# A transformer block on one core: loads of the values ahead of a store, and the scaling by the softmax sum moved from GpSimd to ScalarE's copy

## The chip, the cores and the metric

The kernel runs on one core of a Trainium2 chip. The metric is the device time of one execution in microseconds (us), the median of several runs. Before the change it is 2833.38 us, the median of three runs between 2829.54 and 2840.37 us.

## The reference, cut to what matters

One block of a vision transformer works on 48 x 48 = 2304 tokens of 768 channels, with 12 heads of 64 channels. All inputs and outputs are 32-bit floats.

```python
xn = layernorm(x, ln1_g, ln1_b)
q, k, v = split(xn @ qkv_w + qkv_b)               # 12 heads, 2304 tokens, 64 channels
attn = einsum('bqc,bkc->bqk', q * scale, k)
attn = attn + rel_h[..., :, None] + rel_w[..., None, :]    # one term per key row, one per key column
attn = softmax(attn)
out = einsum('bqk,bkc->bqc', attn, v)
x = x + (out @ proj_w + proj_b)
h = gelu(layernorm(x, ln2_g, ln2_b) @ mlp_w1 + mlp_b1)
return x + (h @ mlp_w2 + mlp_b2)
```

## The kernel before, in words

The kernel has four phases: queries, keys and values (`phase_qkv`), attention (`phase_attention`, L633), the output projection, and the two layers of the MLP. The change lies in the attention alone. To keep precision, every factor is split into a high and a low part, and a product is the sum of three matmuls.

**Groups and steps.** A head's 2304 queries are cut into NCH = 6 groups of 384, so there are 72 groups `g`, with `gi` the number of the group within its head `h`. Each engine runs its own program over `g` (74 turns, two of them to empty the pipeline) and over nine steps `s` in each, and engines meet at semaphores. In step `s` of turn `g` TensorE computes scores for 128 queries and 768 keys of group `g` (L803). VectorE adds the position terms, which GpSimd has prepared (L784, L794), and takes a row minimum (L897). ScalarE's exponential (L958) comes three steps behind. Eleven steps behind, TensorE transposes a piece of the exponentials into PSUM (L839), ScalarE copies its high part out (L939) and VectorE subtracts to get the low part (L908). Thirteen steps behind, TensorE multiplies with the values (L818). So the first product with a head's values is made in step 4 of the turn after the head's first group, the last third of the values is first needed in step 1 of the turn behind that, and the last product of the previous head is made in step 3 of turn `g = 6h + 1`, where it is counted in `multiplied`.

**The end of a group.** At step 3 ScalarE copies the finished output to SBUF (`oT`, L948). In steps 5 to 7 TensorE turns it back, and so adds the two parts in which the rows come, into two halves that lie in PSUM beside the transposed exponentials (`fold`, L829). ScalarE copies these to `halves` (L943), one 128x128 copy per step. VectorE's subtraction of the same step waits for that copy (L907). At the end of step 8 GpSimd adds both halves (L773) and multiplies by the reciprocal of the softmax sums (L775, `weigh`); VectorE has made the reciprocal (L921) one turn earlier. The result `o` is stored by SP (L728).

**SP's queue.** SP runs the loads and stores of the attention in the order in which `head` (L730) writes them down. In turn `gi` of a head it loads the queries and six pieces of position terms of the next group (`load_group`, L703). Then it stores the group two before (`store`, L723), and that waits for GpSimd's multiply (`normed`). Behind the store come, in the first turn of a head, two thirds of the head's values (`load_values`, L717), in the second turn the last third and the keys of the next head (L711). A third of the values is loaded into the one buffer `values` (L645), so it waits until the previous head's last group has been multiplied with that third (`multiplied`, L719). TensorE waits for each third (`v_in`, L863) ahead of the scores of the same step.

Of the kernel before, what the change touches and what calls it, by code (L numbers as in the profile page):

```python
# [14 lines left out]
P = 128  # L15
# [4 lines left out]
HD = C // NH  # L20
# [3 lines left out]
CH = 384  # L24
NCH = TOK // CH
# [8 lines left out]
ALU = mybir.AluOpType  # L34
ACT = mybir.ActivationFunctionType
# [6 lines left out]
def wait(eng, sem, value):  # L42

    if isinstance(value, int) and value <= 0:
        return
    eng.wait_ge(sem, value)
# [555 lines left out]
def load_queries(sp, scr, front, gi, h):  # L602

    p = gi % 2
    for half in range(2):
        sp.dma_start(front["queries"][p][half * HD:(half + 1) * HD, :, :].bitcast(F32),
                     scr["qk"][0, :, ds(h * HD, HD), gi * CH:(gi + 1) * CH].rearrange("a p t -> p a t"))\
            .then_inc(front["q_in"][p], 16)
# [24 lines left out]
def phase_attention(nc, io, con, scr, front, nxt):  # L633
# [8 lines left out]
    with ExitStack() as ctx:  # L642
        n_ = Names(nc, ctx)
# [10 lines left out]
        rinv = [n_.sb(f"rinv{i}", [P, 3]) for i in range(2)]  # L654
        oT = [n_.sb(f"oT{i}", [P, 2, CH]) for i in range(2)]
        halves = n_.sb("halves", [P, 2, 3, HD])
        o = [n_.sb(f"o{i}", [P, 3, HD]) for i in range(2)]
# [7 lines left out]
        def turn_banks(g, s):  # L665
            return turn_ps[(g + s + 1) % 2]
# [5 lines left out]
        biased, lowered, exped = n_.sem("at_biased"), n_.sem("at_lowered"), n_.sem("at_exped")  # L672
        turned, hi_done, lo_done = n_.sem("at_turned"), n_.sem("at_hi_done"), n_.sem("at_lo_done")
        multiplied, oT_done, folded = n_.sem("at_multiplied"), n_.sem("at_oT_done"), n_.sem("at_folded")
        inverted, halved, summed, normed = (n_.sem(f"at_{s}") for s in ("inverted", "halved", "summed", "normed"))
        rows_in = n_.sem("at_rows_in")
        o_out = [n_.sem(f"at_o_out{i}") for i in range(2)]

# [17 lines left out]
        def none(g):  # L696
            return isinstance(g, int) and not 0 <= g < GROUPS

        with nc.Block() as block:

            @block.sync
            def _(sp):
                def load_group(g, gi, h):  # L703
                    if isinstance(g, int) and g >= GROUPS:
                        return
                    wait(sp, scored[1], 9 * (g - 1))
                    wait(sp, biased, 9 * (g - 1))
                    load_queries(sp, scr, front, gi, h)
                    load_terms(sp, scr, front, gi, h)

                def load_keys(h):  # L711
                    wait(sp, scored[1], 9 * NCH * (h - 1))
                    slot = (h % 2) * TOK
                    for i in range(4):
                        load_key_part(sp, scr, front, slot, h, i, k_in)

                def load_values(h, j):  # L717

                    wait(sp, multiplied, 9 * (NCH * h - 1) + 3 * (j + 1) if not isinstance(h, int) or h else 0)  # L719
                    src = scr["v"][j * 6 * P:(j + 1) * 6 * P, ds(h, 1), :, :].rearrange("(t p) h a d -> p (t h) (a d)", p=P)  # L720
                    sp.dma_start(values[:, j * 6:(j + 1) * 6, :].bitcast(F32), src).then_inc(v_in[j], 16)

                def store(g, gi, h):  # L723
                    if none(g):
                        return
                    sp.wait_ge(normed, g + 1)
                    dst = scr["o"][gi * CH:(gi + 1) * CH, ds(h * HD, HD)].rearrange("(a p) c -> p a c", p=P)
                    sp.dma_start(dst, o[gi % 2][:, :, :]).then_inc(o_out[gi % 2], 16)  # L728

                def head(h, more=True):  # L730
                    for gi in range(NCH):
                        g = NCH * h + gi
                        if not (isinstance(g, int) and g == 0):
                            load_group(g + 1, (gi + 1) % NCH, h + (gi + 1) // NCH)
                        store(g - 2, (gi - 2) % NCH, h + (gi - 2) // NCH)
                        later = not (isinstance(h, int) and h == 0)
                        if gi == 0 and later:
                            load_values(h, 0)
                            load_values(h, 1)
                        if gi == 1 and later:  # L740
                            load_values(h, 2)
                        if gi == 1 and more:
                            load_keys(h + 1)

                load_queries(sp, scr, front, 1, 0)
                for j in range(3):
                    load_values(0, j)
                sp.dma_start(w_raw[:, :], io["w_proj"].rearrange("p k c -> p (k c)"))\
                    .then_inc(nxt["w_in"], 16)
                for dst, src in ((con["proj_bias"], "proj_b"), (con["mlp_bias2"], "mlp_b2")):  # L750
                    sp.dma_start(dst[:, :], io[src].to_broadcast([P, C])).then_inc(rows_in, 16)
                for h in range(NH):
                    head(h, more=h < NH - 1)

                for s in range(2):
                    sp.wait_ge(o_out[s], 16 * (GROUPS // 2 - 1))
                sp.wait_ge(added[1], 9 * GROUPS)
                for t in range(2):
                    sp.dma_start(nxt["o"][t][:, :], scr["o"][t * P:(t + 1) * P, :]).then_inc(nxt["o_in"][t], 16)
                store(GROUPS - 2, NCH - 2, NH - 1)  # L760
                store(GROUPS - 1, NCH - 1, NH - 1)
                for s in range(2):
                    sp.wait_ge(o_out[s], 16 * GROUPS // 2)
                sp.wait_ge(rows_in, 32)

            @block.gpsimd
            def _(pool):
                def weigh(g, p):
                    pool.wait_ge(halved, 3 * (g - 1))
                    pool.wait_ge(inverted, 2 * g - 2)  # L770
                    if not none(g - 4):
                        pool.wait_ge(o_out[p], 16 * ((g - 2) // 2))
                    pool.tensor_tensor(o[p][:, :, :], halves[:, 0, :, :], halves[:, 1, :, :], ALU.add).then_inc(summed, 1)  # L773
                    pool.wait_ge(summed, g - 1)
                    pool.tensor_tensor(o[p][:, :, :], o[p][:, :, :],  # L775
                                       rinv[p][:, :].unsqueeze(2).to_broadcast([P, 3, HD]), ALU.mult).then_inc(normed, 1)

                def step(g, p, s):
                    if not none(g):
                        add_terms(g, p, s)  # L780
                    if s == 8 and not none(g - 2):
                        weigh(g, p)

                def add_terms(g, p, s):  # L784
                    n, qt, c = 9 * g + s, s // 3, s % 3
                    if s == 0:
                        pool.wait_ge(rel_in[p], 96 * (g // 2) + 96)
                    wait(pool, added[1], n - 2)
                    cols = relg[p][:, qt, GRID:2 * GRID].rearrange("p (a w) -> p a w", w=BW).unsqueeze(2)\
                        .to_broadcast([P, 3, BH, BW])  # L790
                    for half in range(2):
                        y0 = (2 * c + half) * BH
                        rows = relg[p][:, qt, y0:y0 + BH].unsqueeze(1).unsqueeze(3).to_broadcast([P, 3, BH, BW])
                        last = pool.tensor_tensor(  # L794
                            bias[c][:, half * CH:(half + 1) * CH].rearrange("p (a h w) -> p a h w", h=BH, w=BW),
                            rows, cols, ALU.add)
                    last.then_inc(biased, 1)

                groups(pool, step)

            @block.tensor
# [87 lines left out]
            def _(v):  # L889
                def step(g, p, s):  # L890
                    n, qt, c = 9 * g + s, s // 3, s % 3
                    tile = 3 * p + qt
                    if not none(g):
                        v.wait_ge(biased, n + 1)
                        for j in range(2):
# [4 lines left out]
                                scale=1.0, scalar=HIGHEST, op0=ALU.add, op1=ALU.min,  # L900
# [15 lines left out]
                                        op=ALU.add).then_inc(inverted, 1)  # L916
                    if s == 5 and not none(g - 1):
                        v.wait_ge(inverted, 2 * g - 1)
                        if not none(g - 3):
                            v.wait_ge(normed, g - 2)  # L920
                        v.reciprocal(rinv[1 - p][:, :], total[1 - p][:, :]).then_inc(inverted, 1)  # L921
                    if isinstance(g, int) and g == GROUPS and s >= 3:

# [8 lines left out]
            def _(act):  # L932
                def step(g, p, s):
# [5 lines left out]
                        act.activation(pT_hi[u % 3][:, :, :], turn_banks(g, s)[:, :, 0:CH], ACT.Copy).then_inc(hi_done, 1)  # L939
                    if s in (5, 6, 7) and not none(g - 2):  # L940
                        act.wait_ge(folded, 3 * (g - 2) + s - 4)
                        wait(act, summed, g - 2)
                        act.activation(halves[:, :, s - 5, :], turn_banks(g, s)[:, :, CH:CH + HD], ACT.Copy).then_inc(halved, 1)  # L943
                    if s == 3 and not none(g - 2):
                        act.wait_ge(multiplied, 9 * (g - 1))
                        wait(act, folded, 3 * (g - 3))
# [13 lines left out]
                    if isinstance(g, int) and g == GROUPS and s >= 3:  # L960
# [4 lines left out]
                                       ACT.Copy).then_inc(nxt["w_split"], 1)  # L965

                groups(act, step)


# [586 lines left out]
```

## Time and profile before

| | us |
|---|---|
| median of 3 runs | 2833.38 |
| lowest, highest run | 2829.54, 2840.37 |
| profiled execution | 2839.18 |
| its span, first to last instruction | 2837.3 |
| TensorE matmuls busy in the span | 2733.0 |
| VectorE, ScalarE, GpSimd busy | 1927.4, 1555.6, 1294.0 |

The span is the time from the first to the last instruction in the profiled execution; 1.9 us of its time lie outside. The attention takes 1265 us of the span, from 480 to 1745 us. All times in the rows below count from the start of the span. A window is a stretch between two such times. The clock is what was granted to TensorE, as a share of full speed. The share of busy time is an average: what a wait costs is read from the stretch in which it lies.

### The profile page before, as it was taken

The numbers are of one execution on the slowest core, as the hardware profiler recorded it, in microseconds if no ns is written. First come the engines' busy times: TensorE is split into PE (matmuls) and PEld (weight loads), VectorE is DVE, ScalarE is ACT, GpSimd is POOL, SyncE is SP. The second block draws the span as 40 slices with busy tenths as digits, with TensorE's granted clock in tenths as the row PEclk, the third lists the DMA queues.
The fourth block names the chain that finished last, engine by engine and source line by source line (L and its number), as shares of the span: only waits on it lengthen the run. The fifth ranks groups of instructions, "written<-read, shape, count | busy, mean of one in ns | idle before, by whom it ended". The sixth has DMA issues, their size and how long they took to land. (4 is left out here: it accounts for less than half of the span.)

```text
span 2837.3 us, 71587 instructions
## 1 busy us (share of the span) xinstructions
PE 2733.0 (96%) x27108; PEld 2645.3 (93%) x27108; DVE 1927.4 (68%) x4824; ACT 1555.6 (55%) x3084; POOL 1294.0 (46%) x1611
## 2 busy tenths in 40 slices
PE   6999998999999999999999998898999999999999
PEld 6999996989989999999999998898999999999999
DVE  7732224999999999999999998674444344434443
ACT  4433323989989989999999998342121111111110
POOL 3200004888888888888888885651000001000000
PEclk9999997999999999999999999999999999999999
DMA  4558776132232232232232221785111115110101
GB/s 152 196 180 253 218 230 194 37 72 50 61 71 50 61 71 50 61 72 50 61 72 50 61 55 28 234 300 204 35 51 35 48 67 216 50 33 33 50 17 51
DMA packets 274835, 274.99 MB, mean 97 GB/s; under 512 B 98240, under 2 KB 247232, under 8 KB 274432
## 3 DMA queue, kind: packets, MB, share of 16 engines
q1 hardware_dynamic: 265232, 229.99, 28.0%
q0 software_dynamic: 9328, 41.29, 4.7%
q8 instruction: 178, 2.92, 0.4%
q14 instruction: 97, 0.79, 0.1%
HBM read 172.36 MB, written 98.87 MB: 96 GB/s over the span
## 5 line engine op out<-in xcount | busy, mean ns | idle before, releaser
L818 PE MATMUL out_ps<-pT_hi,values 64*128 64x384 f32 x2592 | 742.6, 358 | 1.3 <-issue 0.8
L794 POOL TENSOR_TENSOR pr_o<-rel 128x384 f32<-128x384 f32 x864 | 701.3, 844 | 52.2 <-POOLq L200 29.4
L818 PE MATMUL out_ps<-pT_lo,values 64*128 64x384 f32 x2592 | 690.4, 337 | 0.0
L958 ACT ACTIVATE probs<-probs,lowest 128x768 f32<-128x768 f32 x648 | 608.7, 939 | 31.9 <-DVE lowest L912 31.9
L908 DVE TENSOR_TENSOR pT_lo<-turn_ps,pT_hi 128x768 fp32r<-128x768 f32 x648 | 617.7, 953 | 2.9 <-ACT pT_hi L939 2.8
L939 ACT ACTIVATE pT_hi<-turn_ps 128x768 fp32r<-128x768 f32 x648 | 526.1, 812 | 51.0 <-PE turn_ps L839 39.1
L809 PE MATMUL score_ps<-keys,queries 64*128 64x384 f32 x1944 | 448.8, 362 | 38.1 <-DMA values<-v_parts 25.7
L897 DVE CUSTOM_DVE_ANT_0 probs<-score_ps,pr_o 128x384 f32<-128x384 f32 x864 | 453.8, 551 | 44.7 <-PE score_ps L809 33.7
L809 PE MATMUL score_ps<-keys 64*128 64x384 f32 x1944 | 441.8, 354 | 2.3 <-DVE low L897 1.0
L818 PEld LDWEIGHTS out_ps<-pT_lo,values 64*128 64x128 f32 x2592 | 423.8, 187 | 0.0
L818 PEld LDWEIGHTS out_ps<-pT_hi,values 64*128 64x128 f32 x2592 | 421.4, 187 | 1.9 <-issue 1.9
L839 PE MATMUL turn_ps<-ident,probs 64*128 64x64 f32 x7776 | 410.1, 224 | 1.8 <-DVE pT_lo L908 1.8
L839 PEld LDWEIGHTS turn_ps<-ident,probs 64*128 64x128 f32 x7776 | 372.9, 143 | 28.5 <-DVE pT_lo L908 3.8
L809 PEld LDWEIGHTS score_ps<-keys,queries 64*128 64x128 f32 x1944 | 320.9, 192 | 63.2 <-DMA values<-v_parts 27.2
L794 POOL TENSOR_TENSOR bias<-rel 128x384 f32<-128x384 f32 x432 | 354.7, 843 | 17.1 <-DVE low L897 17.0
L809 PEld LDWEIGHTS score_ps<-keys 64*128 64x128 f32 x1944 | 315.0, 187 | 25.1 <-DVE low L897 9.7
L1402 ACT ACTIVATE pr_o<-ml_h_ps,ml_b 128x384 f32<-128x384 f32 x96 | 55.8, 582 | 499.5 <-PE ml_h_ps L1220 499.5
L1323 POOL COPY ml_b<-mlp_b 128x3 f32<-128x3 f32 x16 | 5.5, 346 | 676.5 <-ACT pr_o L1402 663.8
L359 PE MATMUL qkv_ps<-xT_hi,keys 128*128 (+1 forms) x864 | 235.1, 344 | 7.4 <-DVE keys L519 6.7
L1435 DVE CAST ml_h_hi<-pr_o 128x384 fp32r<-128x384 f32 x144 | 52.2, 363 | 272.1 <-ACT pr_o L1402 272.0
L1424 DVE TENSOR_TENSOR ml_acc<-ml_acc,ml_o_ps 128x384 f32<-128x384 f32 x192 | 106.4, 554 | 192.3 <-PE ml_o_ps L1370 192.3
L897 DVE CUSTOM_DVE_ANT_0 probs<-score_ps,bias 128x384 f32<-128x384 f32 x432 | 227.9, 553 | 11.8 <-PE score_ps L809 9.8
(145 smaller groups left out, 5530.8 us busy)
## 6 DMA issues: line engine op xcount, KB each, us to landing
qk_parts<-qkv_parts SPq DMA_DIRECT2D x72, 384.0 KB, 2.8
ml_raw<-in_w_up SPq DMA_DIRECT2D x16, 1152.0 KB, 6.1
ml_raw<-in_w_down SPq DMA_DIRECT2D x16, 1152.0 KB, 5.4
rel_q<-qk_parts POOLq DMA_DIRECT2D x48, 288.0 KB, 4.6
v_parts<-qkv_parts SPq DMA_DIRECT2D x36, 384.0 KB, 3.3
queries<-qk_parts SPq DMA_DIRECT2D x72, 192.0 KB, 3.5
keys<-qk_parts SPq DMA_DIRECT2D x48, 288.0 KB, 6.2
keys<-qk_parts SPq DMA_DIRECT2D x72, 192.0 KB, 3.5
```

The lines of the kernel that those rows point to most:

```text
L359: last = pe.matmul(ps[oc][:, 0:CH], wt[:, w0:w0 + P], xt[:, k, ds(ch * CH, CH)], start=(k == 0 and q == 0), stop=(k == KC - 1 and q == 2))
L794: last = pool.tensor_tensor(bias[c][:, half * CH:(half + 1) * CH].rearrange("p (a h w) -> p a h w", h=BH, w=BW), rows, cols, ALU.add)
L809: last = pe.matmul(score_ps[:, r, 0:CH], qg[p][rows, i % 2, at], keys[rows, key:key + CH], start=(i == 0), stop=(i == 2))
L818: last = pe.matmul(out_ps[:, r, 0:CH].rearrange("p (a c) -> p a c", a=2), values[rows, kt, :], part[rows, :, j // 2 * WIDE:(j // 2 + 1) * ...
L839: last = pe.transpose(turn_banks(g, s)[:, r, at:at + HD], probs[3 * p2 + t][rows, kt * P:(kt + 1) * P], con["ident"][rows, rows])
L897: v.tensor_tensor_reduce(out=probs[tile][:, c * KEYS + j * CH:c * KEYS + (j + 1) * CH], in0=score_ps[:, j, 0:CH], in1=bias[c][:, j * CH:(j ...
L908: v.tensor_tensor(pT_lo[u % 3][:, :, :], turn_banks(g, s)[:, :, 0:CH], pT_hi[u % 3][:, :, :].bitcast(F32), ALU.subtract).then_inc(lo_done, 1)
L939: act.activation(pT_hi[u % 3][:, :, :], turn_banks(g, s)[:, :, 0:CH], ACT.Copy).then_inc(hi_done, 1)
L958: act.activation(at, at, ACT.Exp, scale=-1.0, bias=lowest[tile][:, 0:1], accum_out=sums[p2][:, qt, c:c + 1]).then_inc(exped, 1)
L1402: act.activation(y[f][:, :], h_ps[f][:, 0:CH], ACT.Gelu, bias=b1[(j // 3) % 2][:, f:f + 1]).then_inc(gelu, 1)
L1424: v.tensor_tensor(at, at, o_ps[r % 3][:, 0:CH], ALU.add).then_inc(added, 1)
L1435: v.tensor_copy(h_hi[j % 2][:, f, :], y[f][:, :]).then_inc(hi_done, 1)
```

## The change

Three things are edited, all in `phase_attention`. In SP's order, the first third of a head's values (in turn 0) and the last third (in turn 1) are issued ahead of the store of the older group; the second third stays behind it. ScalarE's copy to `halves` takes the reciprocal as a per-partition scale, one column for each 128 queries, and so waits for the reciprocal too (`inverted`). GpSimd's function, now `join`, only adds the halves, and this add counts `normed`; the semaphore `summed` is gone. VectorE's reciprocal, which overwrites the buffer of two groups before, waits for ScalarE's copies of that group (`halved`) in place of GpSimd's multiply.

```diff
--- before.py
+++ after.py
@@ -672,7 +672,7 @@
         biased, lowered, exped = n_.sem("at_biased"), n_.sem("at_lowered"), n_.sem("at_exped")
         turned, hi_done, lo_done = n_.sem("at_turned"), n_.sem("at_hi_done"), n_.sem("at_lo_done")
         multiplied, oT_done, folded = n_.sem("at_multiplied"), n_.sem("at_oT_done"), n_.sem("at_folded")
-        inverted, halved, summed, normed = (n_.sem(f"at_{s}") for s in ("inverted", "halved", "summed", "normed"))
+        inverted, halved, normed = (n_.sem(f"at_{s}") for s in ("inverted", "halved", "normed"))
         rows_in = n_.sem("at_rows_in")
         o_out = [n_.sem(f"at_o_out{i}") for i in range(2)]
 
@@ -732,13 +732,14 @@
                         g = NCH * h + gi
                         if not (isinstance(g, int) and g == 0):
                             load_group(g + 1, (gi + 1) % NCH, h + (gi + 1) // NCH)
-                        store(g - 2, (gi - 2) % NCH, h + (gi - 2) // NCH)
                         later = not (isinstance(h, int) and h == 0)
                         if gi == 0 and later:
                             load_values(h, 0)
-                            load_values(h, 1)
                         if gi == 1 and later:
                             load_values(h, 2)
+                        store(g - 2, (gi - 2) % NCH, h + (gi - 2) // NCH)
+                        if gi == 0 and later:
+                            load_values(h, 1)
                         if gi == 1 and more:
                             load_keys(h + 1)
 
@@ -765,21 +766,17 @@
 
             @block.gpsimd
             def _(pool):
-                def weigh(g, p):
+                def join(g, p):
                     pool.wait_ge(halved, 3 * (g - 1))
-                    pool.wait_ge(inverted, 2 * g - 2)
                     if not none(g - 4):
                         pool.wait_ge(o_out[p], 16 * ((g - 2) // 2))
-                    pool.tensor_tensor(o[p][:, :, :], halves[:, 0, :, :], halves[:, 1, :, :], ALU.add).then_inc(summed, 1)
-                    pool.wait_ge(summed, g - 1)
-                    pool.tensor_tensor(o[p][:, :, :], o[p][:, :, :],
-                                       rinv[p][:, :].unsqueeze(2).to_broadcast([P, 3, HD]), ALU.mult).then_inc(normed, 1)
+                    pool.tensor_tensor(o[p][:, :, :], halves[:, 0, :, :], halves[:, 1, :, :], ALU.add).then_inc(normed, 1)
 
                 def step(g, p, s):
                     if not none(g):
                         add_terms(g, p, s)
                     if s == 8 and not none(g - 2):
-                        weigh(g, p)
+                        join(g, p)
 
                 def add_terms(g, p, s):
                     n, qt, c = 9 * g + s, s // 3, s % 3
@@ -916,8 +913,7 @@
                                         op=ALU.add).then_inc(inverted, 1)
                     if s == 5 and not none(g - 1):
                         v.wait_ge(inverted, 2 * g - 1)
-                        if not none(g - 3):
-                            v.wait_ge(normed, g - 2)
+                        wait(v, halved, 3 * (g - 2))
                         v.reciprocal(rinv[1 - p][:, :], total[1 - p][:, :]).then_inc(inverted, 1)
                     if isinstance(g, int) and g == GROUPS and s >= 3:
 
@@ -939,8 +935,10 @@
                         act.activation(pT_hi[u % 3][:, :, :], turn_banks(g, s)[:, :, 0:CH], ACT.Copy).then_inc(hi_done, 1)
                     if s in (5, 6, 7) and not none(g - 2):
                         act.wait_ge(folded, 3 * (g - 2) + s - 4)
-                        wait(act, summed, g - 2)
-                        act.activation(halves[:, :, s - 5, :], turn_banks(g, s)[:, :, CH:CH + HD], ACT.Copy).then_inc(halved, 1)
+                        wait(act, normed, g - 2)
+                        act.wait_ge(inverted, 2 * g - 2)
+                        act.activation(halves[:, :, s - 5, :], turn_banks(g, s)[:, :, CH:CH + HD], ACT.Copy,
+                                       scale=rinv[p][:, s - 5:s - 4]).then_inc(halved, 1)
                     if s == 3 and not none(g - 2):
                         act.wait_ge(multiplied, 9 * (g - 1))
                         wait(act, folded, 3 * (g - 3))
```

## Rows read from the trace of the kernel before

**Rows 1.** The page's part 1: busy time and share by engine.

```profile
PE 2733.0 (96%) x27108; PEld 2645.3 (93%) x27108; DVE 1927.4 (68%) x4824; ACT 1555.6 (55%) x3084; POOL 1294.0 (46%) x1611
```

**Rows 2.** Waits of TensorE: us in total, times, longest.

```profile
PE score_ps L809 <- DMA values<-v_parts: 25.7, 11, 3.9
```

**Rows 3.** Windows with the wait; sum of eleven, sum of five.

```profile
core 0: us, PE busy (x) PEld busy (x) DVE busy (x) ACT busy (x) POOL busy (x), PEclk, DMA share, GB/s
603.02:626.32 23.30, 19.53 (x261) 18.87 (x259) 17.49 (x51) 16.29 (x33) 15.68 (x21) 0.85 0.47 97
712.92:733.08 20.16, 18.46 (x262) 17.73 (x260) 17.60 (x51) 16.36 (x33) 15.68 (x21) 0.92 0.56 112
...
928.32:947.11 18.79, 17.13 (x262) 16.30 (x260) 17.35 (x51) 16.31 (x33) 15.70 (x21) 1.00 0.58 120
...
sum 222.42, PE 196.57 PEld 187.96 DVE 191.49 ACT 179.40 POOL 172.56; mean PE 17.87 PEld 17.09 DVE 17.41 ACT 16.31 POOL 15.69
...
sum 109.19, PE 93.96 PEld 90.40 DVE 87.43 ACT 81.61 POOL 78.44; mean PE 18.79 PEld 18.08 DVE 17.49 ACT 16.32 POOL 15.69
```

**Rows 4.** Windows of two groups without the wait, columns as above.

```profile
568.39:585.69 17.30, 17.27 (x262) 16.34 (x260) 17.26 (x51) 16.25 (x33) 15.49 (x21) 1.00 0.17 40
626.32:643.64 17.32, 17.28 (x263) 16.30 (x261) 17.26 (x51) 16.25 (x33) 15.50 (x21) 1.00 0.16 39
```

**Rows 5.** Timeline of SP, 585 to 611 us: start, us, line, issues.

```profile
586.11 2.37 SPq L721 DMA_DIRECT2D values<-v_parts  x2
...
590.63 3.84 SPq L622 DMA_DIRECT2D rel<-rel_products  x6
603.02 0.38 SPq L728 DMA_DIRECT2D attention_out<-o  x1
603.44 0.49 SPq L721 DMA_DIRECT2D values<-v_parts  x1
603.98 3.53 SPq L630 DMA_DIRECT2D keys<-qk_parts  x4
```

**Rows 6.** Timeline of TensorE, 604 to 612 us.

```profile
609.55 0.69 PE L809 MATMUL score_ps<-keys,queries 64*128 64x384 f32 x1 [3.77 <-DMA values<-v_parts]
```

**Rows 7.** Window of the matmuls behind that wait, columns as above.

```profile
609.55:615.55 6.00, 6.00 (x54) 5.80 (x54) 3.25 (x10) 1.72 (x3) 1.67 (x3) 0.50 0.89 165
```

**Rows 8.** DMA issues from 603 to 610 us: KB, us to landing.

```profile
values<-v_parts SPq DMA_DIRECT2D x1, 384.0 KB, 6.1
```

**Rows 9.** All 36 issues of the values (L721).

```profile
DMA to landing us min/median/max: 3.3/4.2/6.4
```

**Rows 10.** Timeline of ScalarE, 593 to 605 us.

```profile
593.63 0.87 ACT L948 ACTIVATE oT<-out_ps 128x384 f32<-128x384 f32 x2 [0.64 <-PE out_ps L818]
...
597.62 0.29 ACT L943 ACTIVATE halves<-turn_ps 128x128 f32<-128x128 f32 x1
...
599.43 0.27 ACT L943 ACTIVATE halves<-turn_ps 128x128 f32<-128x128 f32 x1
```

**Rows 11.** ScalarE's groups by shape: busy us, mean ns, idle before.

```profile
L948 ACT ACTIVATE oT<-out_ps 128x384 f32<-128x384 f32 x144 | 62.8, 488 | 46.1 <-PE out_ps L818 46.1
L943 ACT ACTIVATE halves<-turn_ps 128x128 f32<-128x128 f32 x216 | 60.4, 280 | 1.4 <-PE turn_ps L829 1.4
...
L479 ACT ACTIVATE n_y<-n_tp,b1n,g 128x128 f32<-128x128 f32 x108 | 39.6, 466 | 0.0
...
L431 ACT ACTIVATE qk_y<-qkv_ps,qk_b 128x384 f32<-128x384 f32 x36 | 20.9, 582 | 74.8 <-PE qkv_ps L359 74.8
```

**Rows 12.** GpSimd's multiply, from the groups by line.

```profile
L775 POOL TENSOR_TENSOR o<-o,rinv 128x192 f32<-128x192 f32 x72 | 36.6, 508 | 5.7
```

**Rows 13.** Timeline of GpSimd at the end of the attention.

```profile
1769.30 0.51 POOL L775 TENSOR_TENSOR o<-o,rinv 128x192 f32<-128x192 f32 x1
```

**Rows 14.** Timeline of VectorE, 598 to 601 us.

```profile
598.26 0.95 DVE L908 TENSOR_TENSOR pT_lo<-turn_ps,pT_hi 128x768 fp32r<-128x768 f32 x1
...
599.20 0.16 DVE L921 RECIPROCAL rinv<-total 128x3 f32<-128x3 f32 x1
...
600.30 0.95 DVE L908 TENSOR_TENSOR pT_lo<-turn_ps,pT_hi 128x768 fp32r<-128x768 f32 x1
```

## The prediction

> **What bounds the kernel now.** I read the engine totals first, to learn which engine sets the time. TensorE is busy for 2733.0 of 2837.3 us [rows 1], so only time in which TensorE stands still, or runs slowly, can be won. The waits of TensorE come next. The largest that the diff touches is the wait of the score matmuls for the DMA of the values: 25.7 us in 11 pieces, the longest 3.9 us [rows 2]. Eleven is the number of heads after the first, so it is one wait per head.
>
> What such a wait costs in all is read from the windows between two issues of the store in L728, one per query group. An undisturbed group takes 17.30 to 17.32 us with TensorE busy for 17.28 and the granted clock at 1.00 [rows 4]. The eleven groups with the wait take 222.42 us together [rows 3]. Eleven undisturbed ones would take 11 x 17.32 = 190.5 us, so the wait costs 31.9 us, 2.9 per head: more than its 25.7 us of idle time. The clock column tells why. In five of the eleven windows it is 0.85 to 0.92, as in the first two lines of [rows 3]; in the other six it is 1.00, as in the third line. The five alone have a sum of their own, the last line of [rows 3]. In the window with the longest extra (23.30 - 17.32 = 6.0 us) TensorE stands still for 3.77 us, and the first score matmul behind that takes 0.69 us [rows 6]; the granted clock is 0.50 from 609.55 to 615.55 [rows 7], that is 1.2 GHz, against 2.4 GHz in undisturbed groups.
>
> The SP timeline shows why the values are late. Two thirds of a head's values are issued by 588.48 us (586.11 + 2.37), but the last third only at 603.44, right behind the store at 603.02 [rows 5]. That store waits for GpSimd's result of an older group (L726). The transfer of 603.44 took 6.1 us [rows 8], together with the four key parts issued at 603.98 [rows 5], and 603.44 + 6.1 = 609.5 is where TensorE goes on, at 609.55 [rows 6]. A load issued by 588.48 has landed by 594.9, as the slowest of all 36 took 6.4 us [rows 9]. So the wait is for the last third, and no other.
>
> **The change, part by part.**
>
> *The last third ahead of the store.* What is left in front of it is its own condition, `multiplied` at the end of the previous head's last group, and the group load ahead of it in SP's queue. ScalarE's copy in L948 waits for that same count, and starts at 593.63 [rows 10]. The group load's six `rel` DMAs end at 590.63 + 3.84 = 594.47 [rows 5]. So the last third is issued at about 594.5 and lands by 597.8 to 600.9 (3.3 to 6.4 us [rows 9]). TensorE needs it at 609.55 - 3.77 = 605.78. That leaves 4.9 to 8.0 us, more than the longest wait. The pattern repeats from head to head, and the whole 31.9 us go: the idle time, and the slow clock behind it.
>
> At this place a rule can be weighed. By rows, TensorE stands still for 109.19 - 93.96 = 15.2 us in the five windows with a lower clock, and these are 109.19 - 5 x 17.32 = 22.6 us too long [rows 3]; the clock costs some 7 us. The Trainium skill, TensorE: Matmul & The Clock Gate (What's actually happening), says that the throttled state is the default and that activity releases it, so a wait would cost more than its idle time. The trace agrees in five heads of eleven. With the idle time alone the sum is 2839.2 - 25.7 = 2813.5 us, with the windows 2807.3; I take the windows, because they are whole measured groups.
>
> *The first third ahead of the store, the second behind it.* The first was issued at 586.11 without holding anything up, and now goes earlier; the second keeps its place. Neither ended a wait of TensorE. They cost nothing: the lead of the earlier loads covers them, and without it a head would pay a wait like those of [rows 3].
>
> *What SP is moved past.* The store of the older group now stands behind one load's issue (about 0.5 us) and behind the wait for `multiplied`, which ends at 593.6, while the store's own condition came at 603.02 [rows 5]. It loses nothing, and who waits for it (GpSimd, for the output buffer, two groups later) neither. The keys behind it go 0.5 us earlier, with 384 KB less beside them.
>
> *GpSimd's multiply.* 72 instructions of 508 ns [rows 12], 36.6 us of GpSimd's time. In every undisturbed group GpSimd works 15.5 of 17.3 us [rows 4], so this is worth nothing on the path (36.6 us if GpSimd were the bound), except after the last group, where nothing is left beside it: 0.51 us [rows 13].
>
> *ScalarE's copy with a scale.* 216 copies now read a per-partition scale. The trace has no plain copy with a pointer, but near rows: 128x384 with a bias pointer takes 582 ns against 488 without, and 128x128 with two pointers 466 against 280 [rows 11]. Both give 93 to 94 ns per pointer. Bounds are 0 and 186 ns; I take 94, 20.3 us of ScalarE's time in all. On the path it lies only where VectorE waits for the copy before its subtraction (L907, L908). The first copy of a group ends at 597.62 + 0.29 = 597.91, and the subtraction starts at 598.26; the second ends at 599.70 against 600.30 [rows 10, 14]. The lead is 0.35 us or more; all three additions together are 0.28. So it costs nothing in the groups, and about 0.2 us behind the last one, where two copies follow each other.
>
> *The waits.* ScalarE's new wait for the reciprocal is met some 15 us ahead: the reciprocal of a group runs at 599.20 [rows 14], and its first copy one turn after 597.62, at about 614.9. Behind that wait stand the exponentials and the transposed copies; they are not held up. A third met wait has no row of its own; the copies with two have 1.4 us idle ahead of all 216 [rows 11], so I take 0, with 0.1 us each as the upper end. VectorE's new wait is for copies made one turn of the loop before its reciprocal, and met as early.
>
> **Sum.** 2839.2 (the profiled execution) - 31.9 - 0.5 + 0.2 = 2807.0 us. That execution lies 5.8 us above the median of 2833.4, inside the runs' 2829.5 to 2840.4. The removed extras differ from head to head (1.5 to 6.0 us in the windows shown), so the runs may well differ by just these. Then the time after is 2807; if they differ by something else, it is 2833.4 - 32.2 = 2801.2. I forecast 2807.
>
> **The rivals.**
>
> 1. *The clock's part stays*, say because the clock falls at another place, and only the idle time goes: 2813.5. Against it, undisturbed groups hold 1.00 [rows 4]. 10%.
> 2. *ScalarE becomes the bound.* In an undisturbed group it is busy for 16.25 of 17.3 us [rows 4], 1.07 us idle against 0.28 added. If that idle time were all needed elsewhere, the 20.3 us would be exposed: 2827. Against it stands VectorE's lead. 5%. The Trainium skill speaks for this rival: ScalarE: Activation LUTs (Rules for kernel authors) wants a multiply on VectorE rather than ScalarE. No run here shows the multiply on VectorE, which is busy for 17.26 of 17.3 us.
> 3. *The wait moves.* The last third lands late behind the group load's small transfers, or another load becomes the last. Eleven waits of the short kind, 1.5 us as in the third line of [rows 3], give 2807 + 16 = 2823. It needs a landing over 11 us, where 6.4 is the slowest. 4%.
> 4. *Slower, at ScalarE's copy.* If pointer and third wait together lengthen each copy by more than VectorE's lead of 0.35 us, the subtraction starts late in three steps of every group, and TensorE after it. From there each further 0.1 us costs 216 x 0.1 = 21.6 us. At 0.6 us per copy: 2807 + 54 = 2861. For it: the copy does stand ahead of VectorE's wait. Against it: the two pointer rows. 3%.
> 5. *The change doesn't do what it says*, because the wait was for another third: 2839. The landing times speak against it. 1%.
>
> **How the numbers follow.** My forecast has 77%. Something over 0.5% (14 us, about what a measurement of this kernel can tell from no change) is the bound for faster: below 2819.2. The forecast and rival 1 lie below it: 87%. Rivals 2, 3 and 5 are within: 10%. Rival 4 is slower: 3%. The range goes from just under 2801.2 (the sum from the median) to just over rival 1's 2813.5, with some us for the runs' spread on both sides: 2797 to 2817.
>
> **What would show it.** Right: no wait of TensorE for the values after the first head; SP issues the last third some 8.5 us ahead of the store instead of behind it; all groups at 17.3 us with clock 1.00; L943 at about 374 ns; GpSimd with one small instruction per group. Wrong: groups over 17.4 us throughout (ScalarE or VectorE late by the copy), or one longer group per head with a new releaser.

## The result, and the profile after

The changed kernel takes 2805.4 us, the median of four runs (2801.2 to 2808.6), against 2831.7 us for the kernel before beside it. The ratio is 0.9901, with a 95% interval of 0.9873 to 0.9928. In a second session its four runs gave 2800.6 us (2799.1 to 2805.5), ratio 0.9889 (0.9872 to 0.9906). The forecast was 2807 us, in a range of 2797 to 2817.

The first part of the page of the changed kernel answers to [rows 1]:

```profile
PE 2728.8 (97%) x27108; PEld 2639.6 (94%) x27108; DVE 1925.3 (69%) x4824; ACT 1571.1 (56%) x3084; POOL 1257.4 (45%) x1539
```

TensorE's time is hardly shorter, but its share of the span rises. GpSimd has 72 instructions and 36.6 us less, ScalarE 15.5 us more. In TensorE's waits (us in total, times, longest), the values have no row any more, where [rows 2] had the largest that the diff touches. The score matmuls keep their waits from ahead of the first head's products, 7.2 and 5.0 us in the kernel before:

```profile
PE score_ps L806 <- PEq L200: 7.7, 1, 7.7
...
PE score_ps L806 <- DVE low L894: 5.0, 10, 0.8
```

SP's timeline at the same head as in [rows 5] shows all three loads of the values:

```profile
583.88 0.37 SPq L721 DMA_DIRECT2D values<-v_parts  x1
586.42 0.38 SPq L728 DMA_DIRECT2D attention_out<-o  x1
589.32 0.37 SPq L721 DMA_DIRECT2D values<-v_parts  x1
...
591.13 3.84 SPq L622 DMA_DIRECT2D rel<-rel_products  x6
595.02 0.46 SPq L721 DMA_DIRECT2D values<-v_parts  x1
603.75 0.38 SPq L728 DMA_DIRECT2D attention_out<-o  x1
604.18 2.53 SPq L630 DMA_DIRECT2D keys<-qk_parts  x4
```

The last third now goes right behind the group load, at 595.02, 8.7 us ahead of the store that it had to follow. The windows between two stores, with the columns of [rows 3], show three groups; the second is the one that took 23.30 us:

```profile
569.09:586.42 17.33, 17.31 (x262) 16.38 (x260) 17.26 (x51) 16.48 (x33) 15.04 (x20) 1.00 0.24 60
603.75:621.09 17.34, 17.32 (x262) 16.39 (x260) 17.27 (x51) 16.49 (x33) 15.05 (x20) 1.00 0.54 107
621.09:638.42 17.33, 17.31 (x262) 16.38 (x260) 17.26 (x51) 16.48 (x33) 15.02 (x20) 1.00 0.17 39
```

Between the first store of the attention and the 69th, all groups take 17.32 to 17.34 us but for three, of 17.41 to 17.60 us, which were that long before too; the clock stays at 1.00. Between the two profiled executions, 2839.2 and 2808.6 us, the difference of 30.6 us divides so: from the first store (516.39 before, 517.10 after) to the 69th (1726.72 and 1696.18), the time falls by 31.25 us. Ahead of the first store it grows by 0.7 us, and behind the 69th it falls by less than 0.1 us.

### The profile page after: what moved, and what is told of

Same layout as the page of the kernel before. It is cut to its first block and busy times, and to the rows that moved or that the text cites. A ratio compares the mean times of both kernels' runs of the same rounds, so it can differ in the third digit from the quotient of the medians.

```text
span 2806.7 us, 71516 instructions
## 1 busy us (share of the span) xinstructions
PE 2728.8 (97%) x27108; PEld 2639.6 (94%) x27108; DVE 1925.3 (69%) x4824; ACT 1571.1 (56%) x3084; POOL 1257.4 (45%) x1539
## 5 line engine op out<-in xcount | busy, mean ns | idle before, releaser
L956 ACT ACTIVATE probs<-probs,lowest 128x768 f32<-128x768 f32 x648 | 610.1, 941 | 25.4 <-DVE lowest L909 15.5
```

Source lines behind the costliest of these rows:

```text
L956: act.activation(at, at, ACT.Exp, scale=-1.0, bias=lowest[tile][:, 0:1], accum_out=sums[p2][:, qt, c:c + 1]).then_inc(exped, 1)
```

## The experiments

**The new order of the loads alone.** GpSimd keeps its multiply. The diff to the kernel before:

```diff
-                        store(g - 2, (gi - 2) % NCH, h + (gi - 2) // NCH)
                         later = not (isinstance(h, int) and h == 0)
                         if gi == 0 and later:
                             load_values(h, 0)
-                            load_values(h, 1)
                         if gi == 1 and later:
                             load_values(h, 2)
+                        store(g - 2, (gi - 2) % NCH, h + (gi - 2) // NCH)
+                        if gi == 0 and later:
+                            load_values(h, 1)
```

> The kernel before with the new order of the loads alone; GpSimd still adds and multiplies. Theory (the late last third is the whole gain): as the changed kernel, within 1 us of it in the attention: every group 17.32 to 17.34 us, no wait of TensorE for the values after the first head, about 26 to 32 us below the kernel before (ratio 0.989 to 0.991). Rival (the multiply taken off GpSimd brings part of it): half of the gain or less, groups longer than 17.34 us.

Measured: 2804.9 us against 2833.4, ratio 0.9898 (0.9882 to 0.9914), no wait for the values, groups of 17.29 to 17.36 us but for four, of 17.38 to 17.61 us. The whole gain is in the order of the loads.

**The scale in ScalarE's copy alone,** with SP's order of before. The diff to the changed kernel:

```diff
+                        store(g - 2, (gi - 2) % NCH, h + (gi - 2) // NCH)
                         later = not (isinstance(h, int) and h == 0)
                         if gi == 0 and later:
                             load_values(h, 0)
+                            load_values(h, 1)
                         if gi == 1 and later:
                             load_values(h, 2)
-                        store(g - 2, (gi - 2) % NCH, h + (gi - 2) // NCH)
-                        if gi == 0 and later:
-                            load_values(h, 1)
```

> The kernel before in its order of loads, with the scale in ScalarE's copy and GpSimd only adding. Theory: the wait of the last third stays, 11 times, but the store ahead of it comes up to 0.6 us earlier (the multiply is gone from its path, the copy is 0.1 us longer), so each wait is about 0.5 us shorter: 11 x 0.5 = 5.5 us less idle time, and a few us of the slow clock where a wait becomes too short for it; 2 to 12 us below the kernel before (ratio 0.996 to 0.999). Rival A (GpSimd's freed time is what counts): the whole gain, ratio 0.990. Rival B (ScalarE pays for the scale): 5 to 20 us slower than before.

Measured: 2819.6 us, ratio 0.9949 (0.9935 to 0.9963), so 13.7 us faster than before, more than expected. The waits of TensorE:

```profile
PE score_ps L805 <- DMA values<-v_parts: 15.2, 11, 2.4
```

and two of the eleven windows, with their sum, columns as in [rows 3]:

```profile
599.46:617.49 18.03, 17.10 (x262) 16.26 (x260) 17.33 (x51) 16.49 (x33) 15.16 (x20) 1.00 0.59 125
704.13:724.58 20.45, 18.50 (x262) 17.71 (x260) 17.54 (x51) 16.57 (x33) 15.19 (x20) 0.92 0.56 111
...
sum 206.20, PE 190.82 PEld 181.64 DVE 191.22 ACT 181.87 POOL 167.01; mean PE 17.35 PEld 16.51 DVE 17.38 ACT 16.53 POOL 15.18
```

The eleven windows are 206.2 - 190.5 = 15.7 us too long, where [rows 3] gave 31.9: 16.2 us less. As the store no longer waits for the multiply, the last third is issued 2.82 us ahead of the point at which TensorE needs it in the first of these groups, and not 2.34 us (605.78 - 603.44). That is 0.48 us for each of eleven heads, 5.3 us: the expected part. A further 5.1 us is that the transfers themselves were shorter: from issue to TensorE's going on they take 45.9 us in eleven heads here and 51.0 us before. Why is open. The 5.7 us that are left go with the clock, which falls behind two of the waits in place of five.

So the two parts don't add up. Either takes time from the same wait; once the load is ahead of the store, the earlier store has nothing left to give.

**Only the last third, only the first third.** In one kernel the last third alone is moved ahead of the store, in the other the first third alone. The first one's diff to the kernel before:

```diff
+                        later = not (isinstance(h, int) and h == 0)
+                        if gi == 1 and later:
+                            load_values(h, 2)
                         store(g - 2, (gi - 2) % NCH, h + (gi - 2) // NCH)
-                        later = not (isinstance(h, int) and h == 0)
                         if gi == 0 and later:
                             load_values(h, 0)
                             load_values(h, 1)
-                        if gi == 1 and later:
-                            load_values(h, 2)
```

> The kernel before with only the last third of the values moved ahead of the store; the first two thirds stay behind it. Theory (TensorE waits for the last third alone): the same as with all loads in the new order, ratio 0.989 to 0.991, no wait for the values after the first head. Rival (the first third matters too): a wait of TensorE for the values stays in each head, ratio over 0.993.

> The kernel before with only the first third moved ahead of the store; the last third stays behind it. Theory: nothing changes, 11 waits for the values of 1.5 to 3.9 us, about 25 us in all, ratio 0.998 to 1.002. Rival (the first third matters): the waits get shorter, ratio under 0.996.

Measured: with the last third 2805.0 us, ratio 0.9901 (0.9886 to 0.9916), no wait for the values; with the first third 2833.7 us, ratio 1.0002 (0.9991 to 1.0012), and the wait as before:

```profile
PE score_ps L810 <- DMA values<-v_parts: 24.1, 11, 4.1
```

One moved load makes the whole gain.

**The keys a turn later.** If the transfer of the last third is slow because four key parts run beside it, then moving these should shorten the wait without an earlier issue.

```diff
-                        if gi == 1 and more:
+                        if gi == 2 and more:
                             load_keys(h + 1)
```

> The kernel before with its order of the values, but the next head's keys loaded one turn later (gi 2 in place of gi 1), so that they don't run beside the last third of the values. TensorE comes to its wait 2.3 us after that load's issue, and the shortest landing of a load of the values is 3.3 us. Theory (the late issue makes the wait, the keys beside it the rest): 11 waits stay, each 1.0 to 1.6 us, 11 to 18 us in all in place of 24 to 26, and the clock falls in fewer heads: 8 to 18 us below the kernel before (ratio 0.994 to 0.997). Rival A (only the late issue counts): waits as before, ratio 0.999 to 1.001. Rival B (the keys beside it make the whole wait): no waits, ratio 0.990.

Measured: 2828.1 us, ratio 0.9983 (0.9970 to 0.9995). TensorE's waits hardly shrink:

```profile
PE score_ps L809 <- DMA values<-v_parts: 20.8, 10, 3.8
```

The window of the first of these groups, columns as in [rows 3], is as long as before:

```profile
598.62:621.87 23.25, 19.50 (x261) 18.85 (x259) 17.45 (x51) 16.25 (x33) 15.65 (x21) 0.85 0.20 46
```

An eleventh wait, 1.25 us ahead of 712.48 us, stands in this view under VectorE, while the weight load beside it waits for the values. The theory expected 11 to 18 us of idle time and 8 to 18 us of gain; it got some 22 and 3.8. So the keys beside the load make little of the wait. It comes from the late issue: 2.3 us ahead of the need, for a transfer that takes 3.7 to 6.1 us here too. The DMA share of this window is 0.20 against 0.47 in [rows 3], and yet it lasts as long.

**More copies on ScalarE.** To find the point at which ScalarE's copy counts, one or two more scaled copies, which nobody reads, stand ahead of each of the 216. The diff to the changed kernel for one, without the declaration of its buffer and semaphore:

```diff
+                        wait(act, spared[0], 3 * (g - 2) + s - 5)
+                        act.activation(spare[0][:, :, :], turn_banks(g, s)[:, :, CH:CH + HD], ACT.Copy,
+                                       scale=rinv[p][:, s - 5:s - 4]).then_inc(spared[0], 1)
                         act.activation(halves[:, :, s - 5, :], turn_banks(g, s)[:, :, CH:CH + HD], ACT.Copy,
```

> The changed kernel with one more copy of the same kind (scaled, 128x128) on ScalarE ahead of each of the 216, into a buffer that nobody reads. One such copy moves ScalarE's queue by about 0.25 us; VectorE's lead over the first copy of a group is 0.26 us in the trace of the changed kernel (the copy ends at 599.23, the subtraction starts at 599.49), and ScalarE is busy for 16.48 of 17.33 us. Theory (the copy is covered up to that lead): 0 to 0.1 us per group, 0 to 7 us in all, ratio to the kernel before 0.990 to 0.993. Rival (ScalarE's time is already on the path): 0.75 us per group, 54 us, slower than before (ratio 1.009).

> The changed kernel with two more copies ahead of each of the 216. Theory: now past the lead; ScalarE would need 16.48 + 3 x 0.5 = 17.98 us of a group of 17.33 us, and the first subtraction of a group comes 0.24 us late: 0.33 to 0.65 us per group, 24 to 47 us in all over the changed kernel, 2830 to 2855 us. Rival (already on the path): 1.5 us per group, 108 us, about 2913 us. Rival (still covered, something else has more room than read): under 2815 us.

Measured: 2822.0 us with one more (ratio to the kernel before 0.9958, 0.9941 to 0.9974), groups of 17.63 us; 2879.9 us with two, in a single execution, groups of 18.41 us. Both are above what was expected. The timeline of ScalarE with one more copy, in the steps 5 to 7 of a group (start, duration):

```profile
594.71 0.39 ACT L945 ACTIVATE halves<-turn_ps,rinv 128x128 f32<-128x128 f32 x1
...
596.82 0.41 ACT L945 ACTIVATE halves<-turn_ps,rinv 128x128 f32<-128x128 f32 x1
...
598.93 0.44 ACT L945 ACTIVATE halves<-turn_ps,rinv 128x128 f32<-128x128 f32 x1
```

VectorE's timeline at the same steps:

```profile
595.20 0.96 DVE L907 TENSOR_TENSOR pT_lo<-turn_ps,pT_hi 128x768 fp32r<-128x768 f32 x1
...
597.34 0.96 DVE L907 TENSOR_TENSOR pT_lo<-turn_ps,pT_hi 128x768 fp32r<-128x768 f32 x1
...
599.47 0.96 DVE L907 TENSOR_TENSOR pT_lo<-turn_ps,pT_hi 128x768 fp32r<-128x768 f32 x1 [0.23 <-ACT halves L945]
```

Each subtraction starts some 0.1 us after the copy's recorded end, and the third has waited 0.23 us for it. VectorE's waits for these copies, first with one more copy and then with two (us in total, times, longest), have no row in the changed kernel:

```profile
DVE pT_lo L907 <- ACT halves L945: 15.4, 69, 0.4
...
DVE pT_lo L907 <- ACT halves L948: 79.4, 211, 0.7
```

The changed kernel's own timelines show what room there was. ScalarE's, at the three copies of a group:

```profile
598.85 0.38 ACT L940 ACTIVATE halves<-turn_ps,rinv 128x128 f32<-128x128 f32 x1
...
600.72 0.39 ACT L940 ACTIVATE halves<-turn_ps,rinv 128x128 f32<-128x128 f32 x1
...
602.69 0.36 ACT L940 ACTIVATE halves<-turn_ps,rinv 128x128 f32<-128x128 f32 x1
```

VectorE's, at the subtractions behind these:

```profile
599.49 0.95 DVE L905 TENSOR_TENSOR pT_lo<-turn_ps,pT_hi 128x768 fp32r<-128x768 f32 x1
...
601.52 0.95 DVE L905 TENSOR_TENSOR pT_lo<-turn_ps,pT_hi 128x768 fp32r<-128x768 f32 x1
...
603.56 0.95 DVE L905 TENSOR_TENSOR pT_lo<-turn_ps,pT_hi 128x768 fp32r<-128x768 f32 x1
```

The lead is 599.49 - 599.23 = 0.26 us at the first copy, 0.41 us at the second and 603.56 - 603.05 = 0.51 us at the third. It grows, as ScalarE comes to a copy every 1.87 to 1.97 us and VectorE to a subtraction every 2.03 to 2.04 us. With one more copy ScalarE needs 2.11 us per step (594.71, 596.82, 598.93), more than that, and the lead is at 0.1 us throughout: that much is left even where VectorE waits. So the room is the smallest lead less 0.1 us, some 0.16 us per copy. One more copy, of 0.25 us, exceeds it by 0.09 us, in three steps by 0.27 us, and the groups grow by 0.30. Two more exceed it by 0.34 us, in three steps by 1.02 us, and the groups grow by 1.08. Beyond the room ScalarE's time counts in full.

**The last third still later.** The four key parts are put between the store and the load.

```diff
-                        if gi == 1 and later:
-                            load_values(h, 2)
                         if gi == 1 and more:
                             load_keys(h + 1)
+                        if gi == 1 and later:
+                            load_values(h, 2)
```

> The kernel before with the last third of the values still later: behind the four key parts, which stand behind the store. The keys take 3.5 us to issue, so the last third is issued some 5.9 us after TensorE would go on in an unhurried group's time line of 603.44, that is at about 607.0, and lands at 611 to 612, with the keys in front of it on the DMA engines. Theory (each wait costs its idle time and, where the clock falls to 0.50 behind it, about 2.1 us more): 10 waits of 5 to 6.5 us (the last head has no keys to load and keeps its 1.6 us), 52 to 67 us idle, the granted clock below 1.00 in each of these ten groups, groups of 24 to 26 us, in all 72 to 88 us over undisturbed groups in place of 30: 2875 to 2891 us. Rival (the idle time is all that counts, the clock only falls by chance): 52 to 67 us in place of 30: 2855 to 2870 us, clock below 1.00 in half of the groups.

Measured, in a single execution: 2912.1 us, above both, against 2836.3 us beside it. The waits are longer than expected, as the transfer behind the keys took up to 9.7 us. TensorE's waits:

```profile
PE score_ps L809 <- DMA values<-v_parts: 86.4, 11, 10.0
```

The first two and the last of its eleven windows, and the sum of all, columns as in [rows 3]:

```profile
605.34:634.69 29.35, 19.36 (x262) 18.68 (x260) 17.54 (x51) 16.28 (x33) 15.65 (x21) 0.77 0.41 77
721.20:747.95 26.75, 19.14 (x262) 18.40 (x260) 17.58 (x51) 16.34 (x33) 15.66 (x21) 0.81 0.43 85
...
1746.28:1765.03 18.75, 17.08 (x262) 16.25 (x260) 17.35 (x51) 16.27 (x33) 15.68 (x21) 1.00 0.24 57
sum 293.59, PE 207.14 PEld 199.07 DVE 192.47 ACT 179.34 POOL 172.27; mean PE 18.83 PEld 18.10 DVE 17.50 ACT 16.30 POOL 15.66
```

The eleven windows are 293.6 - 190.5 = 103.1 us too long, with 86.4 us of idle time. In all ten heads with a long wait the clock is below 1.00, and those ten groups lose some 17 us beyond the idle time, 1.7 us each. Only the last head, which has no keys to load, keeps 1.00 and its 18.75 us. That long waits cost more than their idle time is shown; the rival, by which the clock falls in half of the groups, is refuted.

**The changed kernel again,** unchanged.

> The changed kernel itself, once more, to see what its runs differ by. Theory (the spread that is left lies ahead of the attention, in the clock between 300 and 420 us): every group of the attention 17.30 to 17.34 us, median 2801 to 2808 us, and the first store of the attention between 511.9 and 517.1 us, the later the longer the run. Rival (the spread lies in the attention): groups that differ from 17.33 us by more than 0.1 us, besides the ones that do so in all profiles.

Measured: 2800.6 us (2799.1 to 2805.5). The profiled execution took 2799.1 us, 9.5 us less than the profiled one of the first session, and its first store of the attention is at 508.17 us, 8.9 us before the other's 517.10; the median and this store lie below the limits expected for them. The groups are the same to 0.04 us. So most of the difference between these two executions lies ahead of the attention. Windows of the first session's profile of the changed kernel there:

```profile
300.00:330.00 30.00, 27.86 (x156) 27.54 (x155) 10.00 (x15) 9.70 (x19) 3.10 (x6) 0.89 0.65 204
330.00:360.00 30.00, 27.71 (x166) 27.39 (x165) 7.08 (x13) 8.01 (x19) 2.07 (x4) 0.94 0.70 211
```

and of the second's:

```profile
300.00:330.00 30.00, 28.03 (x177) 27.71 (x177) 10.10 (x15) 9.81 (x19) 2.83 (x6) 1.00 0.74 220
330.00:360.00 30.00, 29.15 (x184) 28.83 (x183) 7.95 (x16) 8.96 (x22) 2.06 (x4) 1.00 0.72 222
```

TensorE is busy for about as long, but at 0.89 and 0.94 of the clock it gets through 322 recorded matmuls, at 1.00 through 361.

## Why the prediction was right, and where it was not

*The wait and its place.* Right. The wait was for the last third alone: moved alone, it brings the whole gain, and the first third none. The late issue was its cause, and not the keys beside it: taken out of the way, they left most of the wait.

*Its price.* 31.9 us were forecast from whole windows, and 31.25 us were found between the same stores of the two profiled executions. The idle time alone, 25.7 us, would have been too little. The kernel with the longer waits shows a loss beyond the idle time too. The medians alone, 26.3 us apart in the first session and 31.3 in the second, lie by both prices.

*The loads' lead.* Issue expected at 594.5, found at 595.02, with none of the eleven heads waiting; the attention starts 0.7 us later.

*ScalarE's copy.* 374 ns expected, and 379 found:

```profile
L940 ACT ACTIVATE halves<-turn_ps,rinv 128x128 f32<-128x128 f32 x216 | 81.8, 379 | 1.3 <-PE turn_ps L826 1.2
```

The pointer costs 99 ns, against 94 from the near rows, and with a third wait the idle time ahead is no longer than before. It stayed covered: the kernel with the loads alone is not measurably different.

*The clock rule.* The Trainium skill, TensorE: Matmul & The Clock Gate (What's actually happening), calls the throttled state the default, which activity releases. The prediction read from it that a wait costs more than its idle time. In the kernel before that held in five heads of eleven, in the one with waits of 7 to 10 us in ten of ten. The length of a wait did not decide it alone: in the kernel before, the clock fell behind one of 1.70 us, in the second window of [rows 3], and stayed at 1.00 behind one of 2.59 us, in this window:

```profile
1566.87:1586.57 19.70, 17.11 (x262) 16.27 (x260) 17.34 (x51) 16.29 (x33) 15.71 (x21) 1.00 0.56 115
```

*Rival 4's point was wrong, its slope right.* It let ScalarE's copy count from 0.35 us per copy, the whole lead at the first copy. The added copy came to 0.10 + 0.25 = 0.35 us per copy over the kernel before, and cost 0.30 us per group and not nothing. The last 0.1 us of a lead can't be used, so the point is at about 0.25 us. The change, with 0.10, stays below it; that, and not the sum of all three additions against 0.35, is why the copy cost nothing. Beyond the point, 0.25 us more on each of 216 copies would be 54 us by the rival, and 57.9 us lie between one and two more copies.

*The multiply at nothing.* Right for this order of the loads, but not by itself: in the old order the same edit is worth 13.7 us. Of the 16.2 us that its windows lose, the earlier store explains 5.3; why the transfers are shorter too is open. The prediction did not see that both parts shorten one wait.

*Where the runs differ.* The prediction took it that the runs differ by the removed waits, and chose 2807 us over the 2801 us that follow from the median. The changed kernel has no such waits, and its four runs of the first session still spread over 7.4 us; two of its executions 9.5 us apart differ mainly ahead of the attention. The medians of its two sessions, 2805.4 and 2800.6 us, lie by both numbers. That the first lies nearer to 2807 is luck.

## What to carry to other kernels

In a queue that issues in order, look at what each load stands behind: a store that waits for a late result holds up every load written after it, though the two have nothing to do with each other. Price a wait of TensorE by the whole window and not by the idle time. Price a cover by the smallest lead, less what is left of it even where the next engine waits; beyond that the delays of all copies add up. Two edits that shorten the same wait don't add up.

## What the runs showed of the hardware

The transfer of the last third, always 384 KB, took between 3.7 and 6.2 us up to TensorE's going on in the kernel before. It was long in the first and third of these heads with the keys beside it (6.1 and 6.0 us) and without them (6.1 and 5.9 us), but not with GpSimd's multiply gone (3.75 and 3.8 us). Keys in front of it did lengthen it: behind the four key parts it took 7.0 to 9.7 us in ten heads, and 4.0 us in the last, which has no keys to load. In the kernel before, the five of eleven transfers that took over 4.3 us are those in whose time an instruction load of queue q8 ran, and no other; behind the key parts, the five over 8 us are again those. In the kernel with the scale alone and in the one with the keys a turn later, such loads also ran beside transfers of 3.7 to 4.0 us. What lengthens them is left open.
